# A two-layer vision transformer: another load order, fewer and wider evictions in the second attention, and the final norm inside the second experts' program

**Profiler page.** How to read it: one execution, slowest core, us unless ns; L and a number is a source line. 1 busy time by engine, 2 the same in 40 slices (tenths; PEclk the granted TensorE clock), 3 DMA queues, 4 the chain that set the end, 5 groups by cost and what they waited for, 6 DMA issues and landing times. The chain is left out here.

```text
span 1226.2 us, 47279 instructions
## 1 busy us (share of the span) xinstructions
PE 1011.2 (82%) x17232; PEld 899.5 (73%) x17232; DVE 811.1 (66%) x2409; ACT 644.9 (53%) x1721; POOL 586.7 (48%) x780
## 2 busy tenths in 40 slices
PE   2899999984999999998924999999366999999960
PEld 1777777764999988897823787888266888888850
DVE  3788888875777555554524888888486785776543
ACT  2465666654424545554403777767432785666531
POOL 4788888860001466665651333333102455555551
PEclk9999999985999999999966655555555999999995
DMA  5011111104202344456322000000261663552235
GB/s 188 18 43 40 39 39 39 39 14 156 90 25 88 98 110 104 96 120 162 53 41 83 19 27 23 23 23 18 80 227 52 168 161 87 122 121 49 44 51 163
DMA packets 66356, 96.43 MB, mean 79 GB/s; under 512 B 10013, under 2 KB 51071, under 8 KB 65648
## 3 DMA queue, kind: packets, MB, share of 16 engines
q1 hardware_dynamic: 49344, 71.26, 18.2%
q0 software_dynamic: 16896, 23.60, 11.5%
HBM read 68.82 MB, written 29.03 MB: 80 GB/s over the span
## 5 line engine op out<-in xcount | busy, mean ns | idle before, releaser
L859 PE MATMUL m_bank<-m_xt_hl,m_w_hl 128*128 128x128 f16 x4080 | 261.9, 222 | 10.3 <-DVE m_xt_hl L1261 4.6
L859 PEld LDWEIGHTS m_bank<-m_xt_hl,m_w_hl 128*128 128x128 f16 x4080 | 241.1, 99 | 22.7 <-issue 17.5
L1051 POOL DMA_INDIRECT sum<-m_y,m_y_rows x86 | 141.0, 1639 | 165.4 <-DMA sum<-m_y,m_y_rows 100.2
L869 PE MATMUL m_bank<-m_w_hl,m_hid_hl 128*128 128x256 f16 x1740 | 207.3, 273 | 3.6 <-DVE m_y L1253 1.6
L869 PEld LDWEIGHTS m_bank<-m_w_hl,m_hid_hl 128*128 128x128 f16 x1740 | 166.4, 98 | 21.9 <-issue 1.8
L1235 DVE TENSOR_TENSOR m_hid_hl<-m_hidden,m_hid_hl 128x256 f16<-128x256 f32 x290 | 120.2, 423 | 67.5 <-ACT m_hid_hl L971 64.2
L965 ACT ACTIVATE m_hidden<-m_bank,m_b 128x128 f32<-128x128 f32 x328 | 100.2, 365 | 63.7 <-PE m_bank L859 61.3
L1220 DVE TENSOR_TENSOR m_hidden<-m_bank,m_gate 128x256 f32<-128x256 f32 x126 | 52.9, 422 | 98.7 <-ACT m_gate L958 98.0
L971 ACT ACTIVATE m_hid_hl<-m_hidden 128x256 f16<-128x256 f32 x208 | 86.5, 418 | 48.4 <-PE m_bank L869 34.2
L1037 POOL DMA_INDIRECT m_x<-x_split,m_idx x88 | 92.3, 1049 | 35.1 <-PE m_bank L850 17.8
L1037 POOL DMA_INDIRECT m_x<-x_split,plan_index x6 | 6.5, 1081 | 164.4 <-DVE plan_index L1204 152.0
(11 more groups left out here) (269 smaller groups left out, 2292.9 us busy)
## 6 DMA issues: line engine op xcount, KB each, us to landing
plan_w_stage<-experts SPq DMA_DIRECT2D x56, 256.0 KB, 5.2
plan_w_stage<-experts SPq DMA_DIRECT2D x32, 384.0 KB
a_x_in<-patches SPq DMA_DIRECT2D x32, 216.0 KB
x<-a_h SPq DMA_DIRECT2D x128, 37.0 KB
m_rows_in<-x SPq DMA_DIRECT2D x6, 640.0 KB, 6.7
x_split<-m_rows_split SPq DMA_DIRECT2D x6, 640.0 KB
sum<-x SPq DMA_DIRECT2D x1, 2496.0 KB
sum<-m_rows_in SPq DMA_DIRECT2D x19, 128.0 KB
```

What stands on the lines that cost most here:

```text
L859: ins = nc.tensor.matmul(psH[k % NB][:, z, mm], up_w(b, a, z, c, 2 * k + mm), xt[:, r, c], start=i == 0, stop=i == 3 * DC - 1)
L869: ins = nc.tensor.matmul(psY, hid_hl[:, a, m], down_w(b, z, m), start=m == 0 and (a, z) == (0, 0), stop=m == HC - 1 and a == 1)
L1051: nc.gpsimd.indirect_dma_start(out=acc_rows, out_offset=bass.IndirectOffsetOnAxis(ap=y_rows[:, b:b + 1], axis=0), in_=y[:, b], in_offset=N ...
```

**Starting point.**

| what | value |
|---|---|
| median of 3 runs | 1231.71 us (1231.47 to 1234.83) |
| profiled execution, its own time | 1227.93 us |
| its span | 1226.2 us |
| TensorE, VectorE, ScalarE, GpSimd busy | 1011.2, 811.1, 644.9, 586.7 us |
| second attention, 700 to 750 us: TensorE, VectorE, ScalarE, GpSimd busy | 46.36, 41.14, 35.41, 18.72 us |
| granted clock in that stretch | 0.50 |
| second experts, 1000 to 1100 us: TensorE, VectorE busy | 97.64, 69.26 us |
| granted clock in that stretch | 1.00 |
| GB/s moved over the span | 80 |

**Computes.**

```python
h = tokens(x)                                        # (64, 37, 256)
h = layernorm(h + attention_16_heads(h))
h = layernorm(h + shared_expert(h) + top2_of_8_sigmoid_experts(h))
# second attention: 8 heads, low rank
c_q, c_kv = h @ W_DQ + b_DQ, h @ W_DKV + b_DKV       # width 32
q = concat(c_q @ W_UQ + b_UQ, c_q @ W_QR + b_QR)     # 128 + 32 per head
k = concat(c_kv @ W_UK + b_UK, h @ W_KR + b_KR)
v = c_kv @ W_UV + b_UV
h = layernorm(h + softmax(q @ k.T / sqrt(160)) @ v @ W_O + b_O)
# second experts: top 2 of 8, weights by softmax of the chosen logits
h = layernorm(h + sum_e w_e * (gelu(h @ W1[e] + b1[e]) @ W2[e] + b2[e]))
```

**Patch.**

- First attention: the first pair's patches are the first load; the routing tables, the expert weights and the zero rows are loaded at step 6 and no longer ahead of the patches.
- Second attention: keys, query latents and values lie side by side in one tile of 128 partitions (`cat_hl`), with their bias added by a matmul, so that three evictions become one on ScalarE and one on VectorE; the two images' contexts are evicted together. The matrices that query and score products take are padded with zeros to 128 rows. The multiply by the inverse row sums and both additions of epsilon go from VectorE to GpSimd, and the two inverse roots of one step become one operation. GpSimd clears `x` first and the loads wait for that alone.
- Second experts: VectorE copies the next transposed tile ahead of the low halves.
- Final norm: it is done in the second experts' program, in that program's `rows_in`, in place, in groups of 3, 4, 5, 4 and 3 tiles; ScalarE scales all tiles but one.

```diff
@@ first attention, SyncE
+            load_pair(0, 0)
             sp.dma_start(w_stage[:], io["emb_w"]).then_inc(S("setup_in"), 16)
...
-            sp.dma_start(x1[TOKENS:ROWS, :], io["zero_rows"]).then_inc(S("dummy_out"), 16)
             def step(st):
+                if isinstance(st.h, int) and (st.h, st.u) == (1, 2):
+                    later.load(sp, S("later_in"))
+                    plan.load(sp, S("later_in"))
+                    sp.dma_start(x1[TOKENS:ROWS, :], io["zero_rows"]).then_inc(S("dummy_out"), 16)
...
-            loaded = later.load(sp, S("later_in")) + plan.load(sp, S("later_in"))
@@ second experts, SyncE
+            if out_rows is not None:
+                sp.wait_ge(S("scattered"), tiles_before(sp, TE) * 16)
+                for g in range(len(NORM_GROUPS)):
+                    for dram, sbuf in norm_parts(g, acc_rows):
+                        sp.dma_start(sbuf, dram).then_inc(S(f"sum_in{g}"), 16)
...
@@ second experts, VectorE, one tile
-                    if k == PARTS // 2 and not gated:
+                    if k == 0 and not gated:
                         turned(T + 1)
@@ second attention, SyncE
-            sp.wait_ge(S("zeroed"), 5)
+            sp.wait_ge(S("x_zeroed"), 1)
@@ second attention, TensorE
+                nc.tensor.matmul(psC, b_cat_hl[:], ones[:], start=True, stop=False)
-                    ins = products(psQ[h // 4][:, :, h % 4], lambda a, c: m_hl[TOP:TOP + DL + 1, a, h],
-                                   lambda a, c: c_hl[TOP:TOP + DL + 1, b, a].rearrange("r (i q) -> r i q", i=2), 1)
+                    ins = products(psQ[h // 4][:, :, h % 4], lambda a, c: m_hl[:, a, h],
+                                   lambda a, c: cat_hl[:, b4, a, 0:PAIR].rearrange("r (i q) -> r i q", i=2), 1)
...
@@ second attention, ScalarE
-                    nc.scalar.activation(k_hl[0:TOP, b4, 0], psC[0:TOP], ACT.Identity, bias=b_cat_ws[0:TOP, 0:1])
-                    nc.scalar.activation(c_hl[TOP:CAT, b, 0], psC[TOP:CAT], ACT.Identity, bias=b_cat_ws[TOP:CAT, 0:1])
-                    nc.scalar.activation(v_hl[:, b4, 0], psV, ACT.Copy).then_inc(S("latent_high"), 1)
+                    nc.scalar.activation(cat_hl[:, b4, 0], psCV[:], ACT.Copy).then_inc(S("latent_high"), 1)
...
@@ second attention, GpSimd
+                    pool.wait_ge(S("row_inv"), p + 1)
+                    nc.gpsimd.tensor_tensor(flat, flat, row_inv[:].unsqueeze(2).broadcast_to([TRIO, 6, SEQ]), ALU.mult).then_inc(S("prob"), 1)
...
+                    nc.gpsimd.tensor_tensor(var_eps[:, which], moments[:, b, which, 1], eps[:, which], ALU.add).then_inc(S("var_eps"), 1)
+                    pool.wait_ge(S("var_eps"), n + 1)
+                    nc.gpsimd.tensor_tensor(rstd[:, b, which], var_eps[:, which], half_power[:, which], ALU.pow).then_inc(S("rstd"), 1)
@@ second attention, VectorE
-                    nc.vector.scalar_tensor_tensor(k_hl[0:TOP, b4, 1], psC[0:TOP], b_cat_ws[0:TOP, 0:1], k_hl[0:TOP, b4, 0], ALU.add, ALU.subtract)
-                    nc.vector.scalar_tensor_tensor(c_hl[TOP:CAT, b, 1], psC[TOP:CAT], b_cat_ws[TOP:CAT, 0:1], c_hl[TOP:CAT, b, 0], ALU.add, ALU.subtract)
-                    nc.vector.tensor_tensor(v_hl[:, b4, 1], psV, v_hl[:, b4, 0], ALU.subtract).then_inc(S("latent_low"), 1)
+                    nc.vector.tensor_tensor(cat_hl[:, b4, 1], psCV[:], cat_hl[:, b4, 0], ALU.subtract).then_inc(S("latent_low"), 1)
...
-                    nc.vector.tensor_tensor(flat, flat, row_inv[:].unsqueeze(2).broadcast_to([TRIO, 6, SEQ]), ALU.mult).then_inc(S("prob"), 1)
@@ build
-        build_moe(nc, io, routing, x3, x3_split, sum1, plans[1], 1)
-    build_final_norm(nc, sum1, out)
+        build_moe(nc, io, routing, x3, x3_split, sum1, plans[1], 1, out_rows=out)
```

More of the change, by code:

```diff
@@ L201, in _, with load_pair @@
         def _(sp):
+            def load_pair(p, b4):
+                sp.dma_start(x_in[:, b4], io["patches"][bass.ds(p, 1)].rearrange("a k c n -> k (a c) n")).then_inc(S(f"x_in{b4}"), 16)
+            load_pair(0, 0)
             sp.dma_start(w_stage[:], io["emb_w"]).then_inc(S("setup_in"), 16)
@@ L219, in step @@
                     wait(sp, S("x_low"), p - 3)
-                    sp.dma_start(x_in[:, b4], io["patches"][bass.ds(p, 1)].rearrange("a k c n -> k (a c) n")).then_inc(S(f"x_in{b4}"), 16)
+                    if not isinstance(p, int) or p > 0:
+                        load_pair(p, b4)
                 if st.active(6):
@@ L637, in load, with build_moe @@
         return 16
-def build_moe(nc, io, res, x_rows, split_rows, acc_rows, plan, layer, later=None):
+def build_moe(nc, io, res, x_rows, split_rows, acc_rows, plan, layer, later=None, out_rows=None):
     TT = TOK_TILES
@@ L725, in build_moe @@
             b2 = sb("b2", [128, 2, D])
+            stats = sb("stats", [128, TT, 6])
+            moments = sb("moments", [128, TT, 2])
+            var_eps = sb("var_eps", [128, TT])
+            rstd = sb("rstd", [128, TT])
+            shift = sb("shift", [128, TT])
+            half_power = sb("half_power", [128, TT])
         bank = [ctx.enter_context(nc.psum_tensor(f"m{layer}_bank{n}", [128, 512], F32)) for n in range(8)]
@@ L768, in build_moe, with norm_parts @@
         piece = lambda k: slice(k * W // SPLIT, (k + 1) * W // SPLIT)
+        NORM_GROUPS = [range(0, 3), range(3, 7), range(7, 12), range(12, 16), range(16, TT)]
+        full, rest = TOKENS // 128, TOKENS % 128
+        size = lambda t: 128 if t < full else rest
+        on_act = lambda t: t != TT - 2
+        def norm_parts(g, rows):
+            lo, hi = NORM_GROUPS[g][0], min(NORM_GROUPS[g][-1] + 1, full)
+            parts = [(rows[lo * 128:hi * 128, :].rearrange("(t p) d -> p t d", p=128), rows_in[:, lo:hi])]
+            if full in NORM_GROUPS[g]:
+                parts.append((rows[full * 128:TOKENS, :], rows_in[0:rest, full]))
+            return parts
         block = ctx.enter_context(nc.Block())
@@ L817, in _ @@
             sp.wait_ge(S("split_out"), 16 * 5)
+            if out_rows is not None:
[3 more added lines that the diff above has]
+                        sp.dma_start(sbuf, dram).then_inc(S(f"sum_in{g}"), 16)
+                stores = 0
+                for g, tiles in enumerate(NORM_GROUPS):
+                    sp.wait_ge(S("norm_act"), sum(on_act(t) for t in range(tiles[-1] + 1)))
+                    wait(sp, S("norm_dve"), sum(not on_act(t) for t in range(tiles[-1] + 1)))
+                    for dram, sbuf in norm_parts(g, out_rows):
+                        sp.dma_start(dram, sbuf).then_inc(S("norm_out"), 16)
+                        stores += 1
+                sp.wait_ge(S("norm_out"), 16 * stores)
         @block.tensor
@@ L1024, in _ @@
             over_experts(starts, tile)
+            if out_rows is not None:
+                for g, tiles in enumerate(NORM_GROUPS):
+                    act.wait_ge(S("norm_shift"), g + 1)
+                    for t in tiles:
+                        if on_act(t):
+                            nc.scalar.activation(rows_in[0:size(t), t], rows_in[0:size(t), t], ACT.Identity, scale=rstd[0:size(t), t:t + 1],
+                                                 bias=shift[0:size(t), t:t + 1]).then_inc(S("norm_act"), 1)
         @block.gpsimd
@@ L1082, in _ @@
                     scatter(s + b, b)
+            if out_rows is not None:
+                pool.wait_ge(S("norm_set"), 2)
+                for g, tiles in enumerate(NORM_GROUPS):
+                    cols = slice(tiles[0], tiles[-1] + 1)
+                    pool.wait_ge(S("var_eps"), g + 1)
+                    nc.gpsimd.tensor_tensor(rstd[:, cols], var_eps[:, cols], half_power[:, cols], ALU.pow).then_inc(S("rstd"), 1)
             pool.wait_ge(S("scattered"), end * 16)
@@ L1361, in _, with scale @@
             dve.sem_inc(S("y"), 1)
+            def scale(g):
+                tiles = NORM_GROUPS[g]
+                cols = slice(tiles[0], tiles[-1] + 1)
+                dve.wait_ge(S("rstd"), g + 1)
+                nc.vector.scalar_tensor_tensor(shift[:, cols], moments[:, cols, 0], -1.0, rstd[:, cols], ALU.mult, ALU.mult).then_inc(S("norm_shift"), 1)
+                for t in tiles:
+                    if not on_act(t):
+                        nc.vector.tensor_scalar(rows_in[0:size(t), t], rows_in[0:size(t), t], moments[0:size(t), t, 0:1], rstd[0:size(t), t:t + 1],
+                                                ALU.subtract, ALU.mult).then_inc(S("norm_dve"), 1)
+            if out_rows is not None:
+                dve.wait_ge(S("norm_set"), 2)
+                for g, tiles in enumerate(NORM_GROUPS):
+                    cols = slice(tiles[0], tiles[-1] + 1)
+                    dve.wait_ge(S(f"sum_in{g}"), 16 * len(norm_parts(g, out_rows)))
+                    for t in tiles:
+                        nc.vector.bn_stats(stats[0:size(t), t], rows_in[0:size(t), t]).then_inc(S("stats"), 1)
+                    dve.wait_ge(S("stats"), tiles[-1] + 1)
+                    for t in tiles:
```

(142 more changed lines are left out.)

184 lines of the change are left out of this document (37 added, 147 removed).

**Estimate beforehand.** It costed three stages, with the second attention's gain limited by the GpSimd ring and TensorE at half clock. Terms 19 + 4 + 11 + 4 + 5 = 43 us off 1231.7 gave about 1189 us, range 1166 to 1209 us.

**Outcome.** New time over old: 0.9651, so faster.

The changed kernel takes 1188.9 us (median of 4 runs, 1186.87 to 1193.48) against 1232.08 us: a ratio of 0.9651, 95% interval 0.9616 to 0.9685. The span of the profiled execution went from 1226.2 to 1185.1 us, 41.1 us less.

What follows compares the result with a forecast made beforehand.

Steps and rivals of the forecast that it cites:

- five terms: Whole kernel: second attention 19, its earlier first row 4, second experts 11, start 4, end 5 us; sum 43 us.
- the second attention's pairs: Second attention: VectorE sheds about 1.2 us a pair, of which 0.6 us is taken for 32 pairs, 19 us.
- a new ring through GpSimd: Second attention: multiply waits for GpSimd and two semaphores, ring continuing through ScalarE's high half, context eviction and output projection.
- about 0.7 us of room on TensorE at the half clock: Second attention: TensorE's own stream at the half clock leaves about 0.7 us, limiting what comes back.
- The GpSimd link: Second attention: rival where it sets the pace, 1.5 us longer a pair, about 1256 us; slower given 0.03.
- the low end of its range: Whole kernel: 1166 us, the case in which TensorE's clock rises in the attention.
- a margin of 0.14 us: Second experts: of 0.43 us idle weight load a tile, 0.29 us was taken as gain over 38 tiles.
- the missing boundary: End: without the program boundary between last scatter (1195.07) and final norm's load (1204.15), about 5 us go.
- The start: First attention: ScalarE waited 8.45 us for first patches; vector set-up then binds, so 4 us come back.
- The head of the second attention: Second attention's start: GpSimd's memory sets no longer all precede the loads; first row comes about 4 us earlier.

**Why the forecast time was met, and which of its steps were not.**

The forecast was 1189 us with five terms; 1188.9 us were measured. The sum met it because errors on both sides cancelled: the second attention's pairs were put at 19 us and gave 13.0, the second experts at 11 and gave 13.2, the end at 5 and gave 10.3. That they cancelled so closely was luck.

- **Main cause.** No one edit makes the 43 us. By the traces three stages do: the second attention, 17.1 us (it starts 4.1 us sooner and is 13.0 us shorter from its first to its last pair), the second experts, 13.2 us, and the end, 10.3 us. Two of them were tried by taking an edit back. With VectorE's copy of the next transposed tile put back behind two low halves the kernel took 1201.0 us, 12.1 us longer; with the norm as a program of its own it took 1199.9 us, 11.0 us longer (10.2 us in the trace). Of the 13.0 us of the pairs, 5.9 went when the query and score products were taken over 33 and 97 rows instead of 128 (1194.4 us); the other 7.1 us were not divided by a run. The first loads leave about 3 us, by the traces alone.

- **Second attention: wrong in its mechanism.** The forecast took 1.2 us a pair off VectorE's work and let 0.6 us of it come back, over 32 pairs 19 us, with a new ring through GpSimd and about 0.7 us of room on TensorE at the half clock as limits. The room does not come out of its own figures: 46.36 of 50 us busy at 6.47 us a pair leave 0.47 us. VectorE's work did fall by 1.0 us a pair (107.19 us busy in the 20 middle pairs before, 86.86 us after). But the steady pairs went only from about 6.48 to 6.37 us, 2.2 us in 20 pairs; the rest of the 13.0 us came in the first seven distances (42.6 to 36.8 us), while rows loaded in advance were left, and in the last four (22.1 to 17.1 us), when no more were loaded. The limit was one that the forecast had not listed: transfers of 37 rows, 4 x 37 KB in 6.37 us, whose packets fill the time of 1.09 of 16 DMA engines. With loads of 48 rows in the changed kernel it took 1164.5 us, 24.4 us less, at 5.35 us a pair. The same loads in the kernel before changed nothing (ratio 0.9983): something else held it at 6.48 us, which no run names. So most of what the change gave the engines was hidden behind the transfers. How the 1.1 us a pair between 6.48 and 5.35 divide among VectorE's relief, TensorE's risen clock and the new order of VectorE's operations in a step (the diff has that too) is not shown; TensorE had to be relieved as well, as the 119.40 us that it was busy in 20 pairs before are 5.97 us a pair, more than 5.35.

- **The GpSimd link.** The multiply by the inverse row sums, now on GpSimd, was named as the strongest way to a slower kernel, at 1.5 us a pair: with loads of 48 rows the pairs ran at 5.35 us with that link in place, so it takes no more than that.

- **TensorE's clock**: the forecast had its rise only in the low end of its range. The granted clock rose from 0.51 (700 to 820 us before) to 0.81, a mix of the two levels. In the steady pairs, which the transfers held, it could give nothing; with the narrower products, at 0.64, the first and last pairs took 9.2 us longer.

- **Second experts: right in mechanism, a little small.** 11 us were forecast from 0.43 us of idle weight load a tile, less a margin of 0.14 us. The trace before had named no releaser for that idle time (`issue`), so VectorE's copy of the next transposed tile was inferred as its cause. The edit undone confirms it: idle time fell from 16.3 to 1.1 us and was 15.7 us with the copy put back, which cost 12.1 us. The stretch fell by 13.2 us, 0.35 us for each of 38 tiles, so about half of the margin was needed.

- **The end: half of its size.** 5 us were forecast for the missing boundary, 10.3 us came. The step that failed is the last scatter: it was taken as one that the norm must await, and it carries dummy rows. The new load (1163.70 us) starts before that scatter (1164.49 us); the load came 16.1 us behind the last weighted rows and now comes 6.5 us behind them. By the traces, the norm before waited 4.6 us from the last scatter of real rows (1190.51 us) to the dummy one (1195.07 us) and 9.1 us from there to its load (1204.15 us); now the load comes 3.8 us behind the last real scatter (1159.87 us). So the boundary was worth 5.3 us, as forecast, and the scatter no longer awaited 4.6 us; no run takes the two apart.

- **The start: 4 us forecast, about 3 left.** With the first patches loaded ahead of all else the first products began 5.5 us sooner, and the first attention ended 2.8 us sooner. With the old load order the trace gives 3.0 us; the time alone (1192.1 us) does not tell it from noise.

- **The head of the second attention: as forecast**, 4 us against 4.1 us from its program's start to its first statistics, by one pair of traces; no run tried it alone.

**What to carry to other kernels.**

Before crediting an engine's relief, look for the next limit among the transfers too. In this kernel's second attention the DMA share was only 6.8% and looked idle, and it was the same before the change, when the transfers did not hold the pace, and after, when they did. The signs were elsewhere: an even 6.37 us a pair, a compute engine that waits for a load, and longer issues. Where small transfers hold the pace, another row count is worth a try, even at the price of bytes that nobody uses: 48 rows instead of 37 took 24.4 us off here. An instruction on which the bottleneck engine waits is worth putting first in its own engine's order when its inputs are ready: moving one copy was worth 12.1 us here, nearly as much as the rebuilt second attention gave between its first and last pair (13.0 us).

**What was not expected of the hardware.**

- Four transfers a pair of 37 KB, 37 rows each, ran at 24 GB/s and no more; with the loads at 48 rows more bytes went through (31 GB/s at 700 to 820 us). SyncE's two load issues took about 3.2 us where the transfers held the pace and 0.88 us with 48 rows, and its two store issues, which stayed at 37 rows, 2.7 us and 0.71 us.
- With query and score products over 128 rows, partly zeros, TensorE's granted clock was 0.81 in the second attention; with 33 and 97 rows it was 0.64, though TensorE was busy 112.50 us of 120 rather than 93.71. In the kernel before it was 0.51 at 110.39 us of 120. The longer busy time went with the lower clock here.
- The first experts, with the same code, took 357.1 us in one profile and 362.7 us in another of kernels that are the same up to there: a single pair of traces carries some 5 us of such spread.
